# Two attention stages and two norms of a six-layer decoder, with another order of work on the engines

### What is the reference?

```python
x = x + attn(layernorm(x))                       # layer a: self attention, 16 heads of 64
x = x + xattn(ctx, layernorm(x), mask)           # layer b: cross attention to context and latents, 2 heads of 64
x = x + ffn(layernorm(x))                        # layer c: 8 experts, top 2
x = x + attn1(layernorm(x))                      # layer d: self attention, 1 head of 128
x = x + xattn1(layernorm(x), ctx)                # layer e: cross attention, 16 heads of 8, then a relu MLP
x = x + ffn1(layernorm(x))                       # layer f: 16 experts, top 8, and a shared one

def xattn(x, latents, mask, ...):                # layer b
    q = ln @ Wq.T; kv = concatenate([xn @ Wkv.T, ln @ Wlkv.T], axis=1)
    attn = einsum(rmsnorm(q) * SCALE, rmsnorm(k))
    attn = softmax(where(full_mask, attn, -max))
    return (attn @ v).reshape(b, m, INNER) @ Wo.T + bo

def xattn1(x, y, ...):                           # layer e
    q, k, v = x @ Wq + bq, y @ Wk + bk, y @ Wv + bv       # 16 heads of 8
    out = softmax(q k / sqrt(8)) @ v
    return relu(out @ W1 + b1) @ W2 + b2
```

### Which lines change?

Layer b: ACT takes the four units' exponentials in a row and does its four copies behind them. PE turns unit 3 ahead of all sums; the sums are cut 4 + 2 blocks instead of 3 + 3; two PSUM places move so that unit 1's turn has no wait for a copy.

Norms ahead of c and f: each tile has its own variance, its own power on POOL and its own semaphore step. Tile 0 is normalised on ACT, and tile 1, the later one, on DVE. Ahead of c the three filler matmuls go, and the third of the key products (`e_keys(2)`) is cut in two halves, one on each side of `front`; the first keys' copy on ACT moves behind the normalising.

Layer e: POOL splits the maxima of a group in two instructions instead of four. PE's order of scores, turns and sums is another, the last maxima get a PSUM bank of their own, and the last four exponentials each take one half (mt 2, then mt 3) of two banks, so that `e_weigh(3, 2)` waits for two of them. The filler ahead of it goes, and the two residual products move there. In the MLP the second product takes the first half of the hidden columns for both tiles as soon as it is there, and then the second.

```diff
+        def norms(layer, i=NT - 1):
+
+            before = LAYERS[:LAYERS.index(layer)]
+            return sum(NT if x in BY_TILE else 1 for x in before) + (i + 1 if layer in BY_TILE else 1)
...
-        SLOTS += [("m", 2)] + [("t", u) for u in range(8, 14)] + [("m", 3)] + [("t", u) for u in range(14, 24)] + [("m", 4)]
-        LAST_BANKS = (0, 1, 2, 3, 4, 7, 5, 0)
+        SLOTS += [("m", 2)] + [("t", u) for u in range(8, 14)] + [("m", 3)] + [("t", u) for u in range(14, 24)]
+        LAST_BANKS = (0, 1, 3, 7, 4, 5, 2, 3)
 
         def slot_bank(kind, n):
 
             if kind == "t" and n >= 2 * JY * (GY - 1):
                 return LAST_BANKS[n % (2 * JY)]
+            if (kind, n) == ("m", GY):
+                return 2
...
+        LATENTS_AT = (0, N, 0, 0)
         OUT_BANKS = (6, 0)
-        SUM_BANKS = (7, 3, 6, 2)
+        SUM_BANKS = (7, 6, 3, 2)
...
-            inverse_roots(rs[:, 0:NT], mv3[:, 0:NT, 1], S["norm_var"], nth(LAYERS, "c"), S["norm_rstd"])
+            for i in range(NT):
+                inverse_roots(rs[:, i:i + 1], mv3[:, i, 1:2], S["norm_var"], norms("c", i), S["norm_rstd"])
...
-                heads = slice(0, 2) if only is None else slice(only, only + 1)
-                for a in range(heads.start, heads.stop):
-                    nm = NMX[g % 2][:, :].rearrange("p (m a c) -> p m a c", a=2, c=BY)[:, :, a, :]
-                    whole = ME[g % 2][:, :].rearrange("p (m a) -> p m a", a=2)[:, :, a:a + 1]
-                    po.did(nc.gpsimd.tensor_copy(nm[:, :, MX:MX + 1], whole))
-                    po.wait()
-                    last = nc.gpsimd.tensor_tensor(nm[:, :, MX + 1:MX + 2], whole, nm[:, :, MX:MX + 1].bitcast(f32),
-                                                   ALU.subtract)
-                last.then_inc(S["e_nm"], 1)
+                nm = NMX[g % 2][:, :].rearrange("p (n c) -> p n c", c=BY)
+                whole = ME[g % 2][:, :].rearrange("p (n o) -> p n o", o=1)
+                if only is not None:
+                    nm, whole = nm[:, only::2, :], whole[:, only::2, :]
+                po.did(nc.gpsimd.tensor_copy(nm[:, :, MX:MX + 1], whole))
+                po.wait()
+                nc.gpsimd.tensor_tensor(nm[:, :, MX + 1:MX + 2], whole, nm[:, :, MX:MX + 1].bitcast(f32),
+                                        ALU.subtract).then_inc(S["e_nm"], 1)
...
-                    if u == 1 and mt == MT:
-                        pe.wait_ge(S["b_ptc_act"], 1)
-                    bank, c0 = (context, mt * P) if mt < MT else (latents, (mt - MT) * P)
+                    bank, c0 = (context, mt * P) if mt < MT else (latents, LATENTS_AT[u] + (mt - MT) * P)
...
                 if a == 0:
                     pe.wait_ge(S["b_ptc_dve"], HX * (i + 1))
+                if b == 6:
                     pe.wait_ge(S["b_ptc_act"], HX * (i + 1))
...
             b_turn(2)
-            b_weigh(0, 0, 3)
             b_turn(3)
-            b_weigh(0, 3, 6)
-            b_weigh(1, 0, 3)
+            b_weigh(0, 0, 4)
+            b_weigh(0, 4, 6)
+            b_weigh(1, 0, 4)
             b_project(0)
-            b_weigh(1, 3, 6)
+            b_weigh(1, 4, 6)
             b_project(1)
...
-                keep_clock({"c": 2, "f": 6}[L], {"c": 1, "f": 9}[L])
+                if L == "f":
+                    keep_clock(6, 9)
                 front(L, 7, {"c": 7, "f": 5}[L])
+                if L == "c":
+                    e_keys(2, M // 2, M)
...
             e_keys(0)
             e_keys(1)
-            keep_clock(1, 2)
-            pe.wait_ge(S["norm_var"], nth(LAYERS, "c"))
-            e_keys(2)
+            pe.wait_ge(S["norm_var"], norms("c", 0))
+            e_keys(2, 0, M // 2)
...
+                pe.wait_ge(S["e_exp"], 2 * JY * g + (JY + 2 * (mt // 2 + 1) if g == 0 else JY + 2 * (mt - 1)
+                                                     if g == GY - 1 and mt > 1 else JY * (mt // 2 + 1)))
...
             e_weigh(0, 2)
+            e_turned(1, 1)
             e_weigh(0, 3)
-            e_turned(1, 1)
             e_scores(11)
             e_turned(1, 2)
             e_scores(12)
             e_weigh(1, 0)
+            e_scores(13)
             e_maxima(3)
             e_turned(1, 3)
-            e_scores(13)
             e_weigh(1, 1)
             e_turned(2, 0)
             e_scores(14)
             e_weigh(1, 2)
+            e_turned(2, 1)
             e_weigh(1, 3)
-            e_turned(2, 1)
             e_scores(15)
             e_turned(2, 2)
             e_weigh(2, 0)
+            e_maxima(4)
+            e_weigh(2, 1)
             e_turned(2, 3)
-            e_weigh(2, 1)
-            e_maxima(4)
             e_turned(3, 0)
+            e_turned(3, 1)
             e_weigh(2, 2)
-            e_turned(3, 1)
             e_weigh(2, 3)
             e_turned(3, 2)
             e_turned(3, 3)
             e_weigh(3, 0)
             e_weigh(3, 1)
-            keep_clock(1, 4)
+            pe.wait_ge(S["bias_xb"], nth(BIASED, "e"))
+            for i in range(NT):
+                mm(pb(i, 0, D), ident, XB[:, i * D:(i + 1) * D], last=False)
             e_weigh(3, 2)
             e_weigh(3, 3)
             keep_clock(5, 6)
             pe.wait_ge(S["e_otc"], 1)
             for k in range(2):
                 mm(pb(4 + k, 0, N), W1E[:, k * D:(k + 1) * D], OET[:, :]).then_inc(S["e_h"], 1)
-            pe.wait_ge(S["bias_xb"], nth(BIASED, "e"))
-            for i in range(NT):
-                mm(pb(i, 0, D), ident, XB[:, i * D:(i + 1) * D], last=False)
-            pe.wait_ge(S["e_hc"], 2)
-            for i in range(NT):
-                for k in range(2):
+            for k in range(2):
+                pe.wait_ge(S["e_hc"], k + 1)
+                for i in range(NT):
                     last = mm(pb(i, 0, D), H1E[:, k * N + i * P:k * N + (i + 1) * P],
                               col("ew", "w2", k * D, (k + 1) * D), first=False, last=k == 1)
-                last.then_inc(S["e_y"], 1)
+                    if k == 1:
+                        last.then_inc(S["e_y"], 1)
...
+                n, i = nth(LAYERS, layer), 0 if layer in BY_TILE else 1
+                tile = xn[:, i * D:(i + 1) * D]
                 act.wait_ge(S["norm_negmean"], n)
-                A(tile, pb(1, 0, D) if layer == "f" else xt(1), ACT.Identity, bias=negmean[:, 0:1]).then_inc(S["norm_act"], 1)
-                act.wait_ge(S["norm_rstd"], n)
+                A(tile, pb(i, 0, D) if layer == "f" else xt(i), ACT.Identity, bias=negmean[:, 0:1]).then_inc(S["norm_act"], 1)
+                act.wait_ge(S["norm_rstd"], norms(layer, i))
                 act.wait_ge(S["norm_act"], 2 * n - 1)
-                A(tile, tile, ACT.Copy, scale=rs[:, 1:2]).then_inc(S["norm_act"], 1)
+                A(tile, tile, ACT.Copy, scale=rs[:, i:i + 1]).then_inc(S["norm_act"], 1)
...
+            b_exps(2)
+            b_exps(3)
             b_copy(0)
-            b_exps(2)
             b_copy(1)
-            b_exps(3)
             b_copy(2)
             b_copy(3)
...
             def experts(L, inner):
                 normalise(L)
                 if L == "c":
-                    e_high_keys(1)
+                    e_high_keys(0)
                 act.wait_ge(S["norm_xt"], nth(LAYERS, L))
                 n = N if L == "c" else P
                 A(XH[:, 0:n], pb(7, 0, n), ACT.Copy).then_inc(S["experts_xh"], 1)
                 A(XF[:, 0:n], pb(7, 0, n), ACT.Copy).then_inc(S[f"{L}_xf"], 1)
                 if L == "c":
+                    e_high_keys(1)
...
+            act.wait_ge(S["e_u"], MT * (GY - 1))
+            probs = PTE[1][:, :].rearrange("p (j q n) -> p j q n", q=2, n=N)
+            for q in range(2):
+                for a in range(2):
+                    act.wait_ge(S["e_st"], 2 * JY * (GY - 1) + JY + 2 * (a + 1))
+                    bank = slot_bank("t", 2 * JY * (GY - 1) + JY + 2 * a)
+                    both = PS[:, bank * 512:(bank + 2) * 512].rearrange("p (h q n) -> p h q n", q=2, n=N)
+                    A(probs[:, a::2, q, :], both[:, :, q, :], ACT.Exp,
+                      scale=1.0 / math.sqrt(EY)).then_inc(S["e_exp"], 1)
...
+            def tile_variance(i):
+                o.wait()
+                V.bn_aggr(mv3[:, i, :], st3[:, i, 0:9]).then_inc(S["norm_var"], 1)
+
+            def minus_first_mean(layer):
+                dve.wait_ge(S["norm_var"], norms(layer, 0))
+                V.tensor_scalar(negmean[:, 0:1], mv3[:, 0, 0:1], -1.0, None, ALU.mult).then_inc(S["norm_negmean"], 1)
...
             b_add(1)
             o.wait()
             statistics("c", 0)
+            tile_variance(0)
+            minus_first_mean("c")
             b_add(2)
             b_add(3)
             o.wait()
             statistics("c", 1)
+            tile_variance(1)
...
+            dve.wait_ge(S["e_y"], 1)
+            statistics("f", 0)
+            tile_variance(0)
+            dve.wait_ge(S["e_y"], 2)
+            statistics("f", 1)
+            minus_first_mean("f")
+            tile_variance(1)
```

(58 more changed lines are left out.)

4 lines of the change are left out of this document (removed).

### What did one profiled run look like?

The page is one execution under the profiler, slowest core; times in us unless marked ns, Lnnn a source line. Parts: engine busy times, 40 slices in busy tenths (PEclk is TensorE's granted clock), DMA queues, the critical chain, the costliest instruction groups (busy, mean ns, idle before and its releaser), DMA issues.

```text
span 171.6 us, 3359 instructions; the slowest of 8 cores (170.3 to 171.6 us)
## 1 busy us (share of the span) xinstructions
PE 157.1 (92%) x1187; PEld 111.1 (65%) x1187; DVE 108.1 (63%) x297; ACT 100.5 (59%) x244; POOL 80.8 (47%) x162
## 2 busy tenths in 40 slices
PE   6996997999998999989999989999978899999991
PEld 2582775877664656649999566545444446799991
DVE  2565677766615587458965755599877433676674
ACT  2465696666833448376985554777577742664430
POOL 2307329986995539516920302368864600052240
PEclk9999999999999999999999999999999999999999
DMA  5389999459100000000000150000000000000001
GB/s 128 87 132 313 321 306 310 172 167 347 61 4 0 0 0 0 4 0 0 0 4 4 32 227 4 0 0 0 0 4 0 0 4 0 0 4 2 0 0 31
DMA packets 3427, 11.44 MB, mean 67 GB/s; under 512 B 370, under 2 KB 1651, under 8 KB 2644
## 3 DMA queue, kind: packets, MB, share of 16 engines
q1 hardware_dynamic: 3412, 11.24, 21.5%
HBM read 11.11 MB, written 0.13 MB: 65 GB/s over the span
## 4 chain that ended last, share of the span: by engine, by line
PE 67%; DMA 11%; ACT 7%; DVE 6%; issue 3%; SPq 3%; POOL 2%; DVEq 0%; ACTq 0%
PE PS L250 62%; DMA c_w<-in_w 8%; DMA a_wqk<-in_wqk 3%; PE PS L613 2%; ACT b_probs L1206 2%; ACT a_probs L1122 2%; DVE pack_start L1609 1%; PE PS L553 1%; POOL a_probs L453 1%; ACT e_probsT L1343 1%; PE PS L761 1%; DVE e_max L1791 1%; ACT e_hidden L1349 1%; SPq L370 0%; POOL c_w_low L432 0%
## 5 line engine op out<-in xcount | busy, mean ns | idle before, releaser
L250 PE MATMUL PS<-ones_for_clock 128*128 128x512 bf16 x86 | 24.3, 411 | 1.3 <-POOL ones_for_clock L437 1.3
L1791 DVE TENSOR_REDUCE e_max<-PS 128x2 f32<-128x1024 f32 x16 | 19.0, 1222 | 2.4 <-PE PS L250 2.1
L1343 ACT ACTIVATE e_probsT<-PS 128x512 f32<-128x512 f32 x32 | 17.1, 597 | 5.1 <-PE PS L250 5.1
L414 POOL TENSOR_TENSOR rstd<-bn_mean_var,minus_half 128x2 f32<-128x2 f32 (+1 forms) x6 | 4.5, 755 | 32.9 <-DVE bn_mean_var L1369 32.1
L1122 ACT ACTIVATE a_probs<-PS,a_negmax 128x256 f32<-128x256 f32 x32 | 14.8, 475 | 7.8 <-DVE a_negmax L1429 7.8
L1609 DVE SCALAR_TENSOR_TENSOR pack_start<-PS,router,pack_start 128x128 f32<-128x128 f32 x50 | 14.3, 345 | 4.9 <-PE PS L250 4.7
L453 POOL TENSOR_SCALAR a_probs<-a_probs,a_recip 128x256 f32<-128x256 f32 x32 | 14.9, 481 | 5.2 <-DVE a_recip L1441 5.2
L250 PEld LDWEIGHTS PS<-ones_for_clock 128*128 128x128 bf16 x86 | 8.4, 104 | 13.0 <-issue 6.3
L538 POOL TENSOR_TENSOR hidden<-silu,up 128x256 f32<-128x256 f32 x9 | 6.6, 735 | 14.3 <-ACT silu L1259 14.3
L1259 ACT ACTIVATE silu<-PS 128x512 f32<-128x512 f32 (+1 forms) x17 | 9.9, 581 | 4.3 <-PE PS L250 4.3
L432 POOL TENSOR_TENSOR c_w_low<-c_w,c_w_high 128x256 fp32r<-128x256 f32 x16 | 11.6, 727 | 1.3
(11 more groups left out here) (255 smaller groups left out, 426.7 us busy)
## 6 DMA issues: line engine op xcount, KB each, us to landing
c_w<-in_w SPq DMA_DIRECT2D x2, 1024.0 KB, 14.9
pack_fw<-in_fw SPq DMA_DIRECT2D x1, 1104.0 KB, 11.3
f_gate<-in_fg SPq DMA_DIRECT2D x1, 1088.0 KB, 12.8
f_up<-in_fu SPq DMA_DIRECT2D x1, 1088.0 KB, 5.8
pack_cw<-in_cw SPq DMA_DIRECT2D x1, 1028.0 KB, 17.9
pack_ew<-in_ew SPq DMA_DIRECT2D x1, 838.0 KB
pack_aw<-in_aw SPq DMA_DIRECT2D x1, 768.0 KB, 10.2
a_wv<-in_wv SPq DMA_DIRECT2D x2, 256.0 KB, 3.1
```

Source lines behind the costliest of these rows:

```text
L250: return mm_(o, l, r, start=first, stop=last)
L1343: A(PTE[k][:, 2 * j * N:(2 * j + 2) * N], pb(slot_bank("t", u)), ACT.Exp, scale=1.0 / math.sqrt(EY)).then_inc(S["e_exp"], 1)
L1791: V.tensor_reduce(ME[g % 2][:, i * JY:(i + 1) * JY].rearrange("p (h a) -> p h a", a=2)[:, :, a:a + 1], PS[:, w % 2 * 1024:(w % 2 + 1) * 10 ...
```

### How long did it take before?

| | |
|---|---|
| time, 3 runs | 173.47 us median (173.01 to 174.26) |
| the profiled execution | 173.62 us, span 171.6 us on its slowest core |
| PE busy | 157.1 us (92%) |
| DVE busy | 108.1 us (63%) |
| ACT busy | 100.5 us (59%) |
| POOL busy | 80.8 us (47%) |
| granted clock, mean by core | 0.996 to 1.000 |
| chain that ended last, by engine | PE 67%, DMA 11%, ACT 7%, DVE 6% |

### Did it help?

Run time went down by 1.1%.

The kernel took 171.99 us (median of 5 executions, 171.80 to 172.08) against 173.50 us before: 1.51 us less, ratio 0.9888 with a 95% interval of 0.9847 to 0.993. Run again on another chip it took 171.97 us against 173.62, ratio 0.990 (0.9863 to 0.9936).

The account below looks back on a forecast made before the run. Long stretches filled by PE, with short chains through ACT, DVE and POOL between, set the span. Gains 0.5 + 0.2 + 0.5 + 0.45 = 1.65 us, less 0.1, gave 173.47 - 1.55 = 171.9 us, range 170.8 to 173.0.

Parts of the forecast that it names:

- The claim that PE ends layer b about where it did: Layer b: two copies leave the way, but the last turn (0.88 us) precedes the sums; 0 us gained.
- Norm ahead of c: Norm before layer c: filler and half a key product leave PE's way, one-column power under 0.70 us; 0.5 us saved.
- The shorter POOL step and the earlier last maxima: Layer e: they take 0.2 us of ACT's 1.02 us gap ahead of its last eight exponentials.
- 0.1 for new waits: Reordered layer e: 0.1 us taken off the summed gain for new waits.
- The last sums of layer e halved: End of layer e: the last sums, 1.07 us behind the last exponential, are halved; 0.5 us saved.
- MLP and norm ahead of f: Before layer f: half the second MLP product done early, norm by tile starts one power earlier; 0.45 us saved.
- The clock: Start of layer c: fillers gone, granted clock falls from 1.0, 3 to 4 us lost, some 175.5 us; slower by over 1%: 0.05.

### Why was the prediction right?

The change gained 1.51 us (173.50 to 171.99); 1.55 were forecast. The main cause: the short chains between the long stretches of PE became shorter, by 1.65 us in all on a core at full clock, and what was gained there moved everything behind it. The largest piece is the norm ahead of c, 0.82 us (4.12 to 3.30 from the last output product of layer b to the first expert matmul). With layer b and this norm changed alone, 1.18 us of the 1.65 were there and none was lost later. The total was right, but several steps to it were not.

- The claim that PE ends layer b about where it did, counted as 0, failed: it ended 0.36 us earlier. PE did end its sums as late behind the last exponential as before (5.14 us against 5.11 to the end of the last output product), but the last exponential itself ended 0.39 us earlier, and I had taken the turn put in front of the sums as a delay of the same size. It was none: the turn now starts as soon as the last exponential is there, and 40 sums run in 2.40 us without a break, where 48 had stood as 12, 24 and 12. That this makes up for the delay is read from the timelines, not tried.
- Norm ahead of c, 0.5 us: the right mechanism, undersized. Taking out the three fillers and cutting the key product in two, in the kernel before and alone, brought the stretch from 4.12 to 3.59 us, the 0.5 I had for everything. The variance and power by tile, with the copy of the keys moved, made 0.29 more. I had named the shorter power of one column but given it no share of its own, and it took 0.56 us where that of two took 0.70; and I had left out that the later tile's rows no longer share their power with the first. The filler's end that I read, 76.16, wasn't the end of the wait either: the turning started at 76.00, 0.66 us after the rows were there.
- The shorter POOL step and the earlier last maxima, to take 0.2 us of ACT's gap of 1.02 us, less 0.1 for new waits: failed, both in the place and in the sizes, and the errors nearly cancelled. ACT's gap ahead of its last exponentials grew from 1.02 to 2.13 us. Two POOL instructions instead of four, alone, took 0.50 us from the stretch of the maxima (21.78 to 21.28) and nothing from that gap's stretch (7.18): one group earlier PE had waited 0.46 us for POOL, and now didn't. The new order of PE gave 0.77 us back: with all of the change the maxima took 22.01 us and the stretch behind them 7.21 instead of 7.17. With the old order of the last group, and all else changed, that last stretch took 6.50 us, and the kernel 170.10 us.
- The last sums of layer e halved, 0.5 us: 0.33 measured (2.67 to 2.34). The sums started only 0.23 us ahead of the end of the last exponential (138.28 against 138.51), because the two residual products, 0.7 us, stood in front of them on PE. That this is the reason is argued from the timeline, not tried.
- MLP and norm ahead of f, 0.45 us: 0.39 measured, 0.34 of it when this part was changed alone.
- The clock: I named a fall as the way to a slower kernel, but at layer c and from missing fillers; in the traces it stayed at 1.0 there. It fell in layer e instead, in all three falls that a kept trace shows: from 2.4 to 1.2 GHz for 3.4 us, after PE had stood idle for 1.03 us in front of the last maxima (busy 0.97 of 2 us there). Each of twelve executions had one to three cores with the lower mean clock, 0.990, that goes with it. With four filler matmuls in this wait, and nothing else changed, it fell on no core and the kernel took 170.7 us. The Trainium skill, "TensorE: Matmul & The Clock Gate", section "Part 1: The HAM clock gate", says that the half rate is the default, that activity of PE releases it, and that the moment of a switch varies between runs; by that rule the trace agrees, in that cores with the same idle time fell or didn't. The Trainium skill, "TensorE: Matmul & The Clock Gate", section "HAM oscillation", tells of DMA waits as the cause in another kernel; here the wait was for DVE's last maximum and two instructions of 0.2 us on POOL.

So the total was right by luck: it came from errors of opposite sign. On a core at full clock the sum was 1.65 us, the very sum I had before taking off 0.1. But the time is set by the slowest core, and there the fall of the clock took back over 1 us (with the wait filled the longest span was 1.3 us shorter): the longest span went from 171.0 to 170.2 us, only 0.8. The rest of the measured gain, 0.7 to 0.9 us, is outside of the spans: the time exceeded the longest span by 2.66 us in the median before and by 1.80 after. That I hadn't foreseen, and its cause is open.

### What carries over to other kernels?

A long stretch of PE hides nothing: look for the short chains between two such stretches, and take from PE there whatever the next stretch doesn't need (here three fillers and half a product, 0.5 us), and see in the trace that the clock stays. Before a product that waits for another engine is moved forward in PE's order, check that the work it overtakes wasn't what fed a third engine: here it overtook the turn that ACT's next exponentials needed, and cost 0.71 us. And look at the clock of every core after a reordering, not at the mean: here it fell behind a wait of 1.03 us on one to three cores of eight, and the slowest core is the one that is timed.

### What did the runs show of the hardware?

- PE's clock fell after an idle time of 1.03 us with 0.44 us more behind it: mean clock 0.990 on 18 of 96 core executions, and on none of 48 with four matmuls of 512 columns in the first of the two. A core whose clock fell lost 1.1 to 1.2 us in this stretch (8.35 to 8.44 us instead of 7.21 on three cores).
- On POOL, splitting 8 maxima took as long as splitting 4 (0.20 and 0.21 us an instruction against 0.19 and 0.21). The power of one column took 0.56 us, of two 0.70, so two of one column cost 0.4 us more of POOL than one of two, and were still the shorter way for the later tile.
- The time of the kernel less the span of its slowest core isn't a constant: 1.74 to 1.87 us for the changed kernel, 1.95 to 4.0 us before, for the same inputs and outputs.
